# Masks at the end of the scores, fewer parts of the weighted values, and the value bias moved to ScalarE's copy

## The chip, the cores and the metric

The kernel runs on 8 cores of one Trainium2 chip. Each core takes one of the four sequences and one half of the 16 heads and of the output rows; the cores exchange nothing while they run. The time of a run is that of the slowest core, in microseconds.

## The reference

One transformer layer on `x` of shape (4, 1024, 128): causal attention with 16 heads of 64, a residual and a layer norm, then a mixture of experts (16 experts, 2 of them per token, hidden width 64, and two shared ones), a residual and a second layer norm. The reference reshapes `z` from (b, h, s, dh) to (b, s, h·dh) without a transpose, so an output row needs one head alone, and a core with 8 heads makes the 512 output rows of its half.

```python
q = jnp.einsum('bse,hde->bhsd', x, Wq) + bq[None, :, None, :]
k = jnp.einsum('bse,hde->bhsd', x, Wk) + bk[None, :, None, :]
v = jnp.einsum('bse,hde->bhsd', x, Wv) + bv[None, :, None, :]
scores = jnp.einsum('bhsd,bhtd->bhst', q, k) / scale        # scale = sqrt(64)
scores = jnp.where(causal[None, None], -jnp.inf, scores)
att = jax.nn.softmax(scores, axis=-1) / scale
z = jnp.einsum('bhst,bhtd->bhsd', att, v)
z = z.reshape(b, s, h * dh)
return z @ proj
```

Each row of `att` sums to 1/8, because the softmax is divided by `scale` again.

## The kernel before

**Turns.** A core works on 4 pairs of heads (`n`), 8 query tiles of 128 rows in each (`qt`). A step `g = 8n + qt` is one query tile of a pair, and a turn is one head of a step, so there are 64 turns: turn `t` is head `t % 2` of step `t // 2`. Every engine runs through the turns in a loop written by hand (TensorE L687 to L700, ScalarE L818 to L836, VectorE L1020 to L1045), and semaphores alone tie them together. In turn `t` TensorE does, in this order: the transposes of turn `t - 4`, the scores of turn `t`, the part of the weighted values that the table `V_AT` names, what the table `M_AT` names (projections of the next pair, values, the output projection and others, all through the one PSUM bank `ps_m`), and, where `late` is true (L688, turns 17, 33 and 49), the scores only now.

**Scores.** `scores_of_head` (L526) handles query tiles 4 to 7. The keys are cut in two: one half of the array's rows (partitions 0 to 63) multiplies the first `keys_below` keys into one PSUM bank, the other half (partitions 64 to 127) the rest into the next bank, and the two run side by side. To have each head's data on both halves of the partitions, `kq` is a copy of `qk` with the heads swapped, made by DMA. The precision comes from three products (high by high, high by low, low by high), and the causal mask is added by two small bf16 matmuls (`hide_future`, L499), one with 64 columns and one with 128, after the first and after the second product, both on the second half of the rows. `keys_below` gives that half 64 keys fewer than the other (288 and 352 for tile 4), but for tile 7, where each has 512. `scores_of_pair` (L506) handles tiles 0 to 3 with a head on each half of the rows, and its masks fall on both halves.

**Softmax.** VectorE takes the row maximum (L873), ScalarE the exponential with its row sum (L771), VectorE the reciprocal (L879), GpSimd scales (L340), TensorE transposes four turns later (L573), and ScalarE and VectorE each copy one half out of PSUM (`copy_probs`, L746 and L748). Scores of turn `t` go where those of turn `t - 2` lay, so TensorE waits for the exponential of turn `t - 2` (L512, L534).

**Weighted values.** A group `gm = 4n + m` is two query tiles, 2m+2 tiles of keys. `V_AT` spreads it over three turns from `4·gm + 8` on, whatever m is; for m = 0, with two tiles of keys, the first of the three parts is empty. ScalarE's `take_z` (L775) copies the finished group to `zt` in the turn of the last part. For m = 0 it also waits until the four DMAs that carry the pair before from `zt` to `zs` have landed (`z_moved`, L780), since it overwrites `zt`. SyncE issues these four (L322) once the last group of a pair is copied.

**Values and their bias.** `values(t)` (L492) makes 128 rows of V for all 8 heads at once, in turns 0 to 6, in the banks `ps_z` and `ps_m` by turns; VectorE adds the bias, which is a [128, 512] tile loaded by DMA, while it copies them out (L869).

**ScalarE's order in a turn** is: copy of the transposes of turn `t - 4`, exponential of turn `t - 1`, high part of a projection, `take_z`, silu. An engine carries out its instructions in the order written.

## Time and profile before

| | us |
|---|---|
| Median of three runs | 197.54 |
| Lowest and highest | 195.96, 197.97 |
| Profiled execution, whole | 196.09 |
| Its span (core 0, the slowest) | 194.5 |
| Spans of the 8 cores | 189.0 to 194.5 |
| Granted clock, core 0, in the page's 40 slices | 0.6 from 24.3 to 34.0 and from 126.4 to 136.2 us; else 0.7 or 0.9 and more |

The span runs from a core's first to its last instruction, and the execution is 1.6 us longer. All rows below are of that one execution. TensorE's busy time is modelled, since matmuls overlap; what counts for it is the distance from one start to the next. "Idle before" in brackets is how long the engine had stood still, and the name behind the arrow is what released it.

### The profile page before, as it was taken

The numbers are of one execution on the slowest core, as the hardware profiler recorded it, in microseconds if no ns is written. First come the engines' busy times: TensorE is split into PE (matmuls) and PEld (weight loads), VectorE is DVE, ScalarE is ACT, GpSimd is POOL, SyncE is SP. The second block draws the span as 40 slices with busy tenths as digits, with TensorE's granted clock in tenths as the row PEclk, the third lists the DMA queues.
The fourth block names the chain that finished last, engine by engine and source line by source line (L and its number), as shares of the span: only waits on it lengthen the run. The fifth ranks groups of instructions, "written<-read, shape, count | busy, mean of one in ns | idle before, by whom it ended". The sixth has DMA issues, their size and how long they took to land.

```text
span 194.5 us, 5359 instructions; the slowest of 8 cores (189.0 to 194.5 us)
## 1 busy us (share of the span) xinstructions
PE 174.0 (89%) x1668; PEld 124.1 (64%) x1668; DVE 121.6 (63%) x316; ACT 103.0 (53%) x244; POOL 82.7 (42%) x126
## 2 busy tenths in 40 slices
PE   6599889999998999999899999889986899988780
PEld 2366466666755866765586676467754679978570
DVE  0478843886656778664767867565594336626773
ACT  0744453877638558673756865564565624335200
POOL 7398221454453544423253478876388000100033
PEclk9979966999999999999999999966999999999998
DMA  5999940400814400090440018040000004000000
GB/s 99 238 284 200 210 151 2 108 3 3 186 33 110 110 3 0 17 202 3 110 113 0 0 34 185 5 110 3 2 0 3 0 3 108 2 3 0 0 29 27
DMA packets 15322, 13.12 MB, mean 67 GB/s; under 512 B 9280, under 2 KB 11200, under 8 KB 15296
## 3 DMA queue, kind: packets, MB, share of 16 engines
q1 hardware_dynamic: 15008, 12.53, 27.5%
q8 instruction: 14, 0.23, 0.5%
q10 hardware_dynamic: 288, 0.27, 0.5%
q14 instruction: 12, 0.10, 0.2%
HBM read 4.14 MB, written 0.26 MB: 23 GB/s over the span
## 4 chain that ended last, share of the span: by engine, by line
PE 68%; issue 8%; DMA 8%; ACT 7%; DVE 6%; POOL 2%; POOLq 0%; DVEq 0%; SPq 0%; ACTq 0%
PE ps_z L593 17%; PE ps_s L540 14%; PE ps_t L573 11%; DMA kq<-qk 6%; PE ps_s L460 5%; PE ps_s L516 5%; PE ps_m L460 5%; PE ps_m L605 4%; ACT probs L771 3%; DMA raw<-w_qk 2%; POOL rstd L430 1%; PE ps_s L503 1%; PE ps_t L679 1%; PE ps_t L476 1%; ACT pt L746 1%
## 5 line engine op out<-in xcount | busy, mean ns | idle before, releaser
L340 POOL TENSOR_SCALAR probs<-probs,rinv 128x128 f32<-128x128 f32 (+7 forms) x64 | 47.7, 746 | 64.5 <-DVE rinv L879 64.1
L873 DVE TENSOR_REDUCE negmax<-ps_s 128x1 f32<-128x128 f32 (+7 forms) x64 | 48.2, 753 | 23.4 <-PE ps_s L540 14.8
L771 ACT ACTIVATE probs<-ps_s,negmax 128x128 f32<-128x128 f32 (+7 forms) x64 | 47.6, 744 | 6.9 <-DVE negmax L873 6.3
L593 PE MATMUL ps_z<-pt,v 128*64 128x256 f32 (+1 forms) x320 | 41.4, 379 | 0.2 <-DVE pt L748 0.2
L746 ACT COPY pt<-ps_t 128x384 f32<-128x384 f32 (+5 forms) x48 | 23.0, 478 | 29.5 <-PE ps_t L573 28.8
L540 PE MATMUL ps_s<-qk 64*128 64x352 f32 (+4 forms) x96 | 33.2, 438 | 4.4 <-ACT probs L771 3.4
L748 DVE COPY pt<-ps_t 128x384 f32<-128x384 f32 (+5 forms) x48 | 26.6, 553 | 12.9 <-PE ps_t L573 12.5
L540 PE MATMUL ps_s<-kq 64*128 64x352 f32 (+4 forms) x96 | 33.3, 441 | 0.0
L573 PEld LDWEIGHTS ps_t<-ident,probs 64*128 64x128 f32 x576 | 23.4, 142 | 12.8 <-issue 12.2
L573 PE MATMUL ps_t<-ident,probs 64*128 64x64 f32 x576 | 29.8, 234 | 1.6 <-DVE pt L748 1.3
L593 PEld LDWEIGHTS ps_z<-pt,v 128*64 128x64 f32 x320 | 20.0, 138 | 12.3 <-issue 5.7
L540 PEld LDWEIGHTS ps_s<-qk 64*128 64x128 f32 x96 | 18.9, 212 | 8.2 <-issue 8.0
L503 PE MATMUL ps_s<-hide 64*128 64x64 bf16 (+1 forms) x128 | 23.5, 221 | 0.0
L540 PEld LDWEIGHTS ps_s<-kq 64*128 64x128 f32 x96 | 19.0, 213 | 0.3
L516 PE MATMUL ps_s<-qk 64*128 64x128 f32 (+3 forms) x96 | 18.0, 396 | 0.0
L427 POOL TENSOR_TENSOR veps<-mv,epst 128x1 f32<-128x1 f32 x8 | 1.5, 190 | 37.6 <-DVE mv L891 19.5
L460 PE MATMUL ps_m<-split 128*128 128x512 f32 x48 | 15.9, 440 | 0.8 <-DVE v L869 0.7
L460 PE MATMUL ps_s<-xn,split 128*128 128x256 f32 x108 | 15.2, 287 | 0.6 <-DVE probs L972 0.6
L516 PEld LDWEIGHTS ps_s<-qk 64*128 64x128 f32 x96 | 11.9, 196 | 4.3 <-issue 4.0
L460 PEld LDWEIGHTS ps_s<-xn,split 128*128 128x128 f32 x108 | 13.6, 188 | 1.4 <-issue 1.1
L503 PEld LDWEIGHTS ps_s<-hide 64*128 64x128 bf16 x128 | 10.6, 97 | 5.7 <-issue 2.7
L784 ACT COPY zt<-ps_z 128x256 f32<-128x256 f32 x16 | 5.9, 371 | 14.1 <-PE ps_z L593 14.1
(124 smaller groups left out, 210.9 us busy)
## 6 DMA issues: line engine op xcount, KB each, us to landing
kq<-qk SPq DMA_DIRECT2D x8, 512.0 KB, 6.4
kq<-qk SPq DMA_DIRECT2D x8, 256.0 KB, 3.9
zs<-zt SPq DMA_DIRECT2D x16, 128.0 KB, 2.4
raw<-w_gate_up SPq DMA_DIRECT2D x2, 512.0 KB, 6.8
pw<-proj SPq DMA_DIRECT2D x1, 512.0 KB, 9.1
wd<-w_down SPq DMA_DIRECT2D x1, 512.0 KB, 8.4
raw<-w_qk SPq DMA_DIRECT2D x1, 384.0 KB, 7.9
raw<-xT ACTq DMA_DIRECT2D x1, 256.0 KB, 3.7
```

What stands on the lines that cost most here:

```text
L340: nc.gpsimd.tensor_scalar(row, row, rinv[:, h, g % RING:g % RING + 1], SCALE, ALU.mult, ALU.mult).then_inc(probs_done, 1)
L460: last = nc.tensor.matmul(bank, a[x], b[y], start=i == 0, stop=i == 2 and not open_end)
L503: nc.tensor.matmul(tile[:, first:P], hide[rows, version, 0, :], hide[rows, version, 1, first:P], start=False, stop=False)
L516: last = nc.tensor.matmul(score_tile(g, h), x[rows[h], 0, qt * P:(qt + 1) * P], y[rows[h], 1, 0:w], start=i == 0, stop=i == 2)
L540: last = nc.tensor.matmul(score_tile(g, h)[:, keys[s]], source[s][rows[s], x, 0, qt * P:(qt + 1) * P], source[s][rows[s], y, 1, keys[s]], ...
L573: last = nc.tensor.transpose(ps_t[:, half, at:at + DH], probs[rows, head, g % RING, kt * P:(kt + 1) * P], ident[rows, rows])
L593: last = nc.tensor.matmul(ps_z[h * DH:(h + 1) * DH, i0 * P:2 * P], v[:, kt, cols], pt[:, h, gm % 2, kt, i0:2, :].rearrange("p i q -> p (i ...
L605: last = nc.tensor.matmul(ps_m[:, 0:E], zs[:, q].rearrange("p h r -> p (h r)"), pw[:, q, :], start=q == 0, stop=q == HP - 1)
L746: nc.scalar.copy(dst, src).then_inc(evac_act, 1)
L748: nc.vector.tensor_copy(dst, src).then_inc(evac_dve, 1)
L771: nc.scalar.activation(probs[:, h, g % RING, 0:w], score_tile(g, h), ACT.Exp, bias=negmax[:, h, g % RING:g % RING + 1], accum_out=rowsum[: ...
L873: nc.vector.tensor_reduce(negmax[:, h, g % RING:g % RING + 1], score_tile(g, h), AX.X, ALU.max, negate=True).then_inc(max_done, 1)
```

## The change

1. **Masks.** In both score functions the two masks come after all three products, next to each other, and the last of them signals `scores_done`. `keys_below` now cuts the keys in equal halves. Widths of the masks are as before.
2. **Parts.** The weighted values of m = 0 are one part, those of m = 1 are two, the others stay at three. A group with fewer parts is finished one or two turns earlier, and `take_z` moves with it.
3. **Late turns.** Turns 8, 24, 40 and 56 (the first of tile 4 of each pair) now do their scores last, as turns 17, 33 and 49 do.
4. **Values.** ScalarE copies the values, at the head of its turn; VectorE no longer does. The bias is added to z by `take_z`, as `bvs`, one number per partition, which is the bias times 1/8. It is loaded as a [128, 4] tile on ScalarE's queue, behind `bqk`; the [128, 512] load on SyncE's queue is gone. VectorE gets one small scaling.
5. **Weights.** The transpose of the routing weights (`wT`) moves from turn 64 to turn 66.
6. Semaphores: the values have their own (`v_freed`), and the other uses of `ps_m` are counted without them (`FREED_OF`). `sg`'s two buffers get a tile of their own (`sgs`).

```diff
-V_PARTS = 3
+V_PARTS = [1, 2, 3, 3]
-WEIGHTS_TURN = TURNS
+WEIGHTS_TURN = TURNS + 2
 for _gm in range(GROUPS - 1):
-    for _part in range(V_PARTS):
+    for _part in range(V_PARTS[_gm % MT]):
         V_AT.setdefault(min(4 * _gm + V_LAG + _part, TURNS + 1), []).append((_gm, _part))
+FREED_OF = {use: sum(u[0] != "v" for u in M_USES[:i]) for i, use in enumerate(M_USES)}
...
-        bv = sb("bv", [P, HCOLS])
+        sgs = sb("sgs", [P, 2 * CHUNK])
+        bv = sb("bv", [P, NPAIR])
+        bvs = sb("bvs", [P, NPAIR])
...
         def keys_below(g):
-            return min((g % QT + 1) * DH + 32, BANK)
+            return (g % QT + 1) * DH
...
-                sp.dma_start(bv[:, :], d["b_v"]).then_inc(bv_in, 16)
...
                     first = 0 if half == version else DH
-                    nc.tensor.matmul(tile[:, first:P], hide[rows, version, 0, :], hide[rows, version, 1, first:P],
-                                     start=False, stop=False)
+                    last = nc.tensor.matmul(tile[:, first:P], hide[rows, version, 0, :], hide[rows, version, 1, first:P],
+                                            start=False, stop=version == 1)
+                    if version == 1:
+                        last.then_inc(scores_done, 1)
...
                     for i, (x, y) in enumerate(((0, 0), (0, 1), (1, 0))):
                         for s in range(2):
-                            last = nc.tensor.matmul(score_tile(g, h)[:, keys[s]],
-                                                    source[s][rows[s], x, 0, qt * P:(qt + 1) * P],
-                                                    source[s][rows[s], y, 1, keys[s]],
-                                                    start=i == 0, stop=i == 2)
-                        if i < 2:
-                            hide_future(score_tile(g, h)[:, w - P:w], 1, i)
-                    last.then_inc(scores_done, 1)
+                            nc.tensor.matmul(score_tile(g, h)[:, keys[s]],
+                                             source[s][rows[s], x, 0, qt * P:(qt + 1) * P],
+                                             source[s][rows[s], y, 1, keys[s]],
+                                             start=i == 0, stop=i == 2 and s == 0)
+                    for version in range(2):
+                        hide_future(score_tile(g, h)[:, w - P:w], 1, version)
...
-                    late = 1 < turn < TURNS and turn % (2 * QT) == 1
+                    late = 1 < turn < TURNS and turn % (2 * QT) in (1, QT)
...
+                def take_values(t):
+                    act.wait_ge(m_filled, M_OF["v", t] + 1)
+                    nc.scalar.copy(v[:, t, :], v_bank(t)).then_inc(v_freed, 1)
...
                 def take_z(gm):
                     n, m = divmod(gm, MT)
                     act.wait_ge(pv_done, gm + 1)
                     if m == 0:
                         at_least(act, z_moved, n * 64)
...
-                    nc.scalar.copy(dst, src).then_inc(z_done, 1)
+                    if gm == 0:
+                        act.wait_ge(scaled, 2)
+                    nc.scalar.activation(dst, src, ACT.Identity, bias=bvs[:, n:n + 1]).then_inc(z_done, 1)
...
+                act.dma_start(bv[:, :], d["b_v"]).then_inc(bias_in, 16)
...
-                act.wait_ge(bias_in, 16)
+                act.wait_ge(bias_in, 32)
...
                 for turn in range(LAST_TURN):
+                    for use in M_AT.get(turn - 1, ()):
+                        if use[0] == "v":
+                            take_values(use[1])
                     if turn >= T_LAG:
                         copy_probs(act, True, *divmod(turn - T_LAG, 2))
...
                     for gm, part in V_AT.get(turn, ()):
-                        if part == V_PARTS - 1:
+                        if part == V_PARTS[gm % MT] - 1:
                             take_z(gm)
...
-                def take_values(t):
-                    dve.wait_ge(m_filled, M_OF["v", t] + 1)
-                    if t == 0:
-                        dve.wait_ge(bv_in, 16)
-                    nc.vector.tensor_tensor(v[:, t, :], v_bank(t), bv[:, :], ALU.add).then_inc(m_freed, 1)
...
+                        nc.vector.tensor_scalar(bvs[:, :], bv[:, :], SCALE, None, ALU.mult).then_inc(scaled, 1)
```

**ScalarE around turn 24.** Here the second pair passes from tile 3 (512 keys) to tile 4 (640 keys). Before, from `take_z` of the first pair's last group (`zt<-ps_z`, turn 22) to that of the second pair's first group (turn 26); `probs<-ps_s` is an exponential, `pt<-ps_t` a copy of transposes:

```order
L784 COPY zt<-ps_z 128x16x16 [waits pv_done]
L746 COPY pt<-ps_t 128x2x2x64 [waits t_done,pv_done]
L771 ACTIVATE probs,rowsum<-ps_s,negmax 128x512 [waits max_done,t_done]
L762 ACTIVATE qk<-ps_m,bqk 128x512 [waits m_filled]
L771 ACTIVATE probs,rowsum<-ps_s,negmax 128x512 [waits max_done,t_done]
L746 COPY pt<-ps_t 128x2x3x64 [waits t_done,pv_done]
L771 ACTIVATE probs,rowsum<-ps_s,negmax 128x640 [waits max_done,t_done] x2
L784 COPY zt<-ps_z 128x16x16 [waits pv_done,z_moved]
```

With the change, the same stretch:

```order
L793 ACTIVATE zt<-ps_z,bvs 128x16x16 [waits pv_done]
L749 COPY pt<-ps_t 128x2x2x64 [waits t_done,pv_done]
L774 ACTIVATE probs,rowsum<-ps_s,negmax 128x512 [waits max_done,t_done]
L765 ACTIVATE qk<-ps_m,bqk 128x512 [waits m_filled]
L774 ACTIVATE probs,rowsum<-ps_s,negmax 128x512 [waits max_done,t_done]
L793 ACTIVATE zt<-ps_z,bvs 128x16x16 [waits pv_done,z_moved]
L749 COPY pt<-ps_t 128x2x3x64 [waits t_done,pv_done]
L774 ACTIVATE probs,rowsum<-ps_s,negmax 128x640 [waits max_done,t_done] x2
```

The `take_z` that waits for `z_moved` stood behind both exponentials of 640 keys and now stands ahead of both, and ahead of the copy of the transposes of turn 21. The same happens in turns 40 and 56. In turn 8 there is no pair before, and no such wait.

**TensorE in turns 23 to 25.** Before, from the projection (`ps_m<-split`, turn 23) over the scores of turn 24 to the transposes of turn 21, which stand in turn 25:

```order
L460 MATMUL ps_m<-split 128x512 [waits m_freed]
L460 MATMUL ps_m<-split 128x512 x2
L540 MATMUL ps_s<-qk 128x352 [waits probs_done,exp_done,m_freed,swapped]
L540 MATMUL ps_s<-kq 128x288
L503 MATMUL ps_s<-hide 128x64
L540 MATMUL ps_s<-qk 128x352
L540 MATMUL ps_s<-kq 128x288
L503 MATMUL ps_s<-hide 128x128
L540 MATMUL ps_s<-qk 128x352
L540 MATMUL ps_s<-kq 128x288
L573 MATMUL ps_t<-ident,probs 128x64 [waits evac_act,evac_dve,z_done,probs_done]
L573 MATMUL ps_t<-ident,probs 128x64 x11
```

With the change:

```order
L462 MATMUL ps_m<-split 128x512 [waits m_freed]
L462 MATMUL ps_m<-split 128x512 x2
L594 MATMUL ps_z<-pt,v 64x256 [waits probs_done,evac_act,evac_dve,z_done]
L594 MATMUL ps_z<-pt,v 64x256
L594 MATMUL ps_z<-pt,v 64x128 x2
L542 MATMUL ps_s<-qk 128x320 [waits exp_done,m_freed,swapped]
...
L542 MATMUL ps_s<-kq 128x320
L505 MATMUL ps_s<-hide 128x64
L505 MATMUL ps_s<-hide 128x128
L574 MATMUL ps_t<-ident,probs 128x64 [waits probs_done,evac_act,evac_dve]
L574 MATMUL ps_t<-ident,probs 128x64 x11
```

The weighted values of the pair's first group (`ps_z<-pt,v`, which stood in turns 25 and 26) now come ahead of the scores of turn 24, and the two masks stand at the scores' end.

**ScalarE in turns 0 to 6.** Before, the eight copies of the values were VectorE's. With the change ScalarE has them between its exponentials, which begin:

```order
L780 COPY v<-ps_z 128x512 [waits m_filled]
L774 ACTIVATE probs,rowsum<-ps_s,negmax 128x128 [waits max_done]
L780 COPY v<-ps_m 128x512 [waits m_filled]
L774 ACTIVATE probs,rowsum<-ps_s,negmax 128x128 [waits max_done]
L780 COPY v<-ps_z 128x512 [waits m_filled]
L774 ACTIVATE probs,rowsum<-ps_s,negmax 128x256 [waits max_done]
L780 COPY v<-ps_m 128x512 [waits m_filled]
L774 ACTIVATE probs,rowsum<-ps_s,negmax 128x256 [waits max_done]
L780 COPY v<-ps_z 128x512 [waits m_filled]
L749 COPY pt<-ps_t 128x2x64 [waits t_done]
L774 ACTIVATE probs,rowsum<-ps_s,negmax 128x384 [waits max_done]
```

Five of the eight copies (`v<-ps_z` and `v<-ps_m`, 512 columns each) stand in these rows; the other three follow in turns 6 and 7.

## Rows read from the trace of the kernel before

**Rows 1.** Page, part 4: the chain that ended last, by engine.
```profile
PE 68%; issue 8%; DMA 8%; ACT 7%; DVE 6%; POOL 2%; POOLq 0%; DVEq 0%; SPq 0%; ACTq 0%
```

**Rows 2.** Cores: span and mean granted TensorE clock.
```profile
core 0: 194.5 us, clock 0.952
...
core 5: 189.0 us, clock 0.998
core 6: 193.6 us, clock 0.964
```

**Rows 3.** Timeline of TensorE, core 0, scores of turn 31: start, us, what.
```profile
75.52 0.47 PE L540 MATMUL ps_s<-qk 64*128 64x512 f32 x1
75.83 0.38 PE L540 MATMUL ps_s<-kq 64*128 64x512 f32 x1
75.83 0.20 PE L503 MATMUL ps_s<-hide 64*128 64x64 bf16 x1
75.87 0.47 PE L540 MATMUL ps_s<-qk 64*128 64x512 f32 x1
76.05 0.39 PE L540 MATMUL ps_s<-kq 64*128 64x512 f32 x1
...
76.23 0.48 PE L540 MATMUL ps_s<-qk 64*128 64x512 f32 x1
76.64 0.96 PE L460 MATMUL ps_m<-split 128*128 128x512 f32 x3
```

**Rows 4.** Chain in order of time, core 0: start, us, what (merged).
```profile
64.25 0.37 PE ps_z L593 x4
64.62 0.64 PE ps_t L573 x16
...
69.48 0.58 PE ps_z L593 x4
...
78.79 1.01 PE ps_z L593 x8
```

**Rows 5.** Timeline, core 0, turns 23 to 27.
```profile
58.81 2.74 SPq L322 DMA_DIRECT2D zs<-zt  x4
...
60.22 0.39 PE L540 MATMUL ps_s<-qk 64*128 64x352 f32 x1 [0.65 <-ACT probs L771]
...
62.22 0.79 ACT L771 ACTIVATE probs<-ps_s,negmax 128x640 f32<-128x640 f32 x1
62.32 0.65 PE L593 MATMUL ps_z<-pt,v 128*64 128x256 f32 x4
...
63.25 0.42 PE L540 MATMUL ps_s<-qk 64*128 64x416 f32 x1 [0.27 <-ACT probs L771]
...
64.92 0.36 ACT L784 COPY zt<-ps_z 128x256 f32<-128x256 f32 x1
65.16 0.42 PE L540 MATMUL ps_s<-kq 64*128 64x416 f32 x1
```

**Rows 6.** Page, part 6: DMA issues, KB each, us from issue to landing.
```profile
zs<-zt SPq DMA_DIRECT2D x16, 128.0 KB, 2.4
```

**Rows 7.** Waits of TensorE, core 0, 115 to 145 us.
```profile
PE ps_s L540 <- ACT probs L771: 1.6, 1, 1.6
```

**Rows 8.** Windows, core 0: length, busy PE PEld DVE ACT POOL, clock, DMA share, GB/s.
```profile
12.00:25.50 13.50, 11.87 (x81) 7.51 (x81) 10.82 (x27) 6.44 (x20) 8.47 (x10) 0.99 1.05 226
...
129.00:130.00 1.00, 1.00 (x7) 0.65 (x6) 0.73 (x4) 0.95 (x3) 0.74 (x2) 0.50 0.63 160
```

**Rows 9.** Timeline of TensorE, core 5: turns 7 and 10.
```profile
23.85 0.93 PE L460 MATMUL ps_m<-split 128*128 128x512 f32 x3 [0.66 <-DVE v L869]
...
28.92 0.45 PE L540 MATMUL ps_s<-qk 64*128 64x416 f32 x1
```

**Rows 10.** Groups by line, core 0: a 512-column ScalarE pass out of PSUM.
```profile
L762 ACT ACTIVATE qk<-ps_m,bqs 128x512 fp32r<-128x512 f32 x6 | 4.1, 687 | 2.9 <-PE ps_m L460 2.9
```

**Rows 11.** Timeline of TensorE, core 0, turn 8.
```profile
25.46 0.39 PE L540 MATMUL ps_s<-qk 64*128 64x352 f32 x1 [0.97 <-DMA kq<-qk]
```

More of the change, by code:

```diff
@@ L512, in scores_of_pair @@
                     at_least(pe, exp_done, 2 * g - 2 if qt > 0 else 2 * g + heads[-1] - 1)
[L513 removed]
+                    pe.wait_ge(m_freed, FREED_OF["qk", n, 1] + 1)
                     for i, (x, y) in enumerate(((hi, hi), (hi, lo), (lo, hi))):
                         for h in heads:
[L516 to L524 removed]
+                            nc.tensor.matmul(score_tile(g, h), x[rows[h], 0, qt * P:(qt + 1) * P],
+                                             y[rows[h], 1, 0:w], start=i == 0, stop=False)
+                    if g == 0:
+                        pe.wait_ge(consts, 1)
+                    for version in range(2):
+                        for h in heads:
+                            hide_future(score_tile(g, h)[:, w - P:w], h, version)
                 def scores_of_head(g, h):
@@ L586, in weighted_values @@
                         if n == 0:
-                            pe.wait_ge(m_freed, M_OF["v", QT - 1] + 1)
+                            pe.wait_ge(v_freed, QT)
                         at_least(pe, z_done, gm)
-                    for kt in range(part * (2 * m + 2) // V_PARTS, (part + 1) * (2 * m + 2) // V_PARTS):
+                    for kt in range(part * (2 * m + 2) // V_PARTS[m], (part + 1) * (2 * m + 2) // V_PARTS[m]):
                         i0 = max(kt - 2 * m, 0)
@@ L596, in weighted_values @@
                                                     start=kt == 0, stop=kt == 2 * m + 1)
-                    if part == V_PARTS - 1:
+                    if part == V_PARTS[m] - 1:
                         last.then_inc(pv_done, 1)
@@ L700, in _ @@
                         gate_up(FFN_TURNS.index(turn))
-                for part in range(V_PARTS):
+                for part in range(V_PARTS[-1]):
                     weighted_values(GROUPS - 1, part)
@@ L1020, in _ @@
                 for turn in range(LAST_TURN):
-                    for use in M_AT.get(turn - 1, ()):
-                        if use[0] == "v":
-                            take_values(use[1])
                     if turn >= T_LAG:
@@ L1114 @@
             "b_qk": qk_b[:, half].transpose(2, 0, 1),
-            "b_v": np.broadcast_to(v_b[half], (P, HCOLS)),
+            "b_v": v_b[half].T,
         }
```

42 lines of the change are left out of this document (17 added, 25 removed).

## The prediction

> **What bounds the kernel.** The chain of waits comes first: 68% of what ended last is TensorE, so an edit that shortens TensorE's stream counts and one on another engine mostly doesn't [rows 1]. The cores come next. They do equal work, yet their spans run from 189.0 to 194.5 us, and the order follows the granted clock: 0.998 on core 5, 0.964 on core 6 (193.6), 0.952 on core 0 (194.5) [rows 2]. The windows show the form it has: core 0 falls to 0.50 of full speed, 1.2 GHz, some time after TensorE had stood [rows 8]. It does so twice: behind the wait for `kq` at 25.46 [rows 11], and here at 129 us, behind 1.6 us of waiting for an exponential [rows 7]. The two stretches cost it 194.5 - 189.0 = 5.5 us against core 5; half of that each, less a part for the wait for `kq`, is some 2.5. Last, I read the timeline of the turns in which a pair goes from tile 3 to tile 4 (23 to 27, again 39 to 43 and 55 to 59), where TensorE waits twice on ScalarE, 0.65 and 0.27 us [rows 5]. I call them the seams.
>
> **Masks.** On the mask's half of the array a product starts at 75.52, its mask at 75.83, the next product at 75.87 and the last at 76.23; where no mask comes between, products are 0.22 us apart (75.83 to 76.05) [rows 3]. A mask between products thus costs 0.36 - 0.22 = 0.14, 0.10 of it before the mask starts. From the last product to the next work on the full array are 0.41 [rows 3]. With the masks last, the two gaps of 0.14 go, one entry of 0.10 comes back, then the step from mask to mask and 128 mask columns. The trace has no mask behind a mask. Nearest are the transposes, with small loads and 64 columns: 16 in 0.64 us over both halves, 0.08 for each on its half [rows 4]. I take 0.07 for the step (bf16 loads are lighter) and 0.05 for the columns, so a call saves 0.28 - 0.10 - 0.07 - 0.05 = 0.06 us, about 0.07 as the exit overlaps a little. It is between 0.14 (step and columns hidden) and -0.01 (the step costs 0.14, like a mask now). For tiles 4 to 6 the even cut takes back 3 times 32 columns, 0.04 at the 512 columns in 0.22 of rows 3, which leaves 0.03. There are 51 calls in the kernel, 19 for pairs and 32 for heads, of which 24 are tiles 4 to 6: 27 x 0.07 + 24 x 0.03 = 2.6 us, of which I count nine tenths, **-2.3**, as TensorE is nearly always busy; the bounds make +1.2 to -5.6.
>
> The Trainium skill says in "TensorE: Matmul & The Clock Gate", section LDWEIGHTS, that loading weights takes 1/1.2 ns per column whatever the rows, 107 ns for 128. By it, an estimate, a mask behind a mask costs 0.04 more than I took and the term is some 1.9 us smaller; the transposes' 0.08 per load speaks against it.
>
> **Parts.** A part with 4 instructions takes 0.58, one with 8 takes 1.01 [rows 4], so each has 2 x 0.58 - 1.01 = 0.15 that doesn't depend on its length. Groups with m = 1 lose one part in each of 4 pairs, on the path: **-0.6**. For m = 0 the work moves to the seam, below.
>
> **Start.** ScalarE gains 8 copies of 0.69 [rows 10], 5.5 us, in a stretch of 13.5 us in which it is busy 6.4 [rows 8]. 11.9 fits, though barely. Carried on turn by turn with these durations, the copies free `ps_z` and `ps_m` in time until value tile 7, and TensorE's projection of turn 7 starts near 23.55 and not 23.85, where it waits 0.66 for VectorE today [rows 9]. The weighted values then fill the time in which turn 8's exponential is awaited, and turn 10 comes near 28.2 and not 28.92 [rows 9]: **-0.7**. It is between -1.3 (the 0.66 gone and as much again in turns 8 to 10) and +1.2 (twice the 0.66, if ScalarE's own small waits add up and the values queue behind them). The bias's 256 KB less at 226 GB/s [rows 8] lets `kq` land 1.1 us earlier, more than the 0.97 that core 0 stands for it [rows 11]; other cores don't wait there, so I count nothing and keep 1 us for the range. The added [128, 4] load lands like `bqk` before its first user; nothing. The move of `wT` I set at nothing too: two small matmuls (16 take 0.64 [rows 4]) change place, and the work behind them waits for the same release of `ps_m`. The bias in `take_z` is one operand more to the same copy; nothing.
>
> **The seams.** Here the change adds a wait. `take_z` of a pair's first group waits until the four DMAs of the pair before have landed. They are issued from 58.81 on for 2.74 us, so the last starts near 60.95, and with 2.4 to landing [rows 6] it is there at 63.35. Today that `take_z` runs at 64.92, after both exponentials of 640 keys, and waits for nothing [rows 5]. With the change it stands in ScalarE's order ahead of the copy of turn 21's transposes and of the exponential of turn 24, which runs at 62.22 today [rows 5]. ScalarE stands with it until 63.4; then come 0.36 for it and 0.5 for the copy of 384 columns (512 take 0.69 [rows 10]), and the exponential starts at 64.2, **2.0 us late**. The scores of turn 26 wait for that one: from its start to theirs are 1.03 (62.22 to 63.25), so they start at 65.25. From there to the scores of turn 27 are 1.91 today (63.25 to 65.16), less the 0.37 part between them that has moved away [rows 4]: 66.8 against 65.16. A seam costs **+1.6**. That holds in turns 24, 40 and 56, not in turn 8, where no pair comes before: **+4.8**. The weighted values ahead of the scores of turn 24 fill the 0.65 there, which gains nothing, as the DMAs' clock runs from the last `take_z` and not from TensorE. Bounds: 1.0 (masks and parts take some of it) to 2.1 for each seam.
>
> VectorE and SyncE have nothing in the seam that could let the exponential past, since ScalarE alone has it. Behind it also stands the exponential of turn 25, which follows at once and is in time for turn 27.
>
> **The clock.** Today TensorE goes from the scores of turn 25 to weighted values at 62.32 [rows 5]. Those have moved ahead of turn 24, so from there on it has nothing until 65.25: a hole of 3 us, three times, on all cores. Today's longest in a seam is 1.6 [rows 7], and core 0 fell to 1.2 GHz behind it [rows 8]; core 5 has no such fall [rows 2]. I take it that most cores fall behind a hole of 3. The slowest then has three stretches of 2.5 and, where TensorE waits in turn 64, a shorter one as core 6 has today (193.6 - 189.0 - 2.5, less its share of the start, some 1.3): 8.8 against 5.5 today, **+3.3**, between -2.5 (one stretch, as the wait for `kq` goes) and +6.5.
>
> The same page of the Trainium skill (Part 1, the HAM clock gate) has the low rate as the default that activity lifts. The row at 0.50 behind the wait agrees with it.
>
> **Sum.** -2.3 - 0.6 - 0.7 + 4.8 + 3.3 = +4.5, against the profiled execution of 196.09: 200.6, which I give as **200.4**. The median of the runs shown, 197.54, is 1.5 above that execution, so against it the change is 1.4% slower.
>
> **Rivals.**
> - *The wait is hidden, and the change does what it says.* If the DMAs land before `take_z` needs them, the seam's 1.6 go and the parts of m = 0 give 0.2 each. It needs a landing 2 us earlier than rows 5 and 6 make it; nothing in the trace shows that. 196.1 - 3.6 - 0.6 - about 1 for the clock, as the hole before turn 56 is filled: 190.9. The masks at their good end would bring the time near it too. This one ends on the other side; it decides from a landing before 61.4.
> - *The wait is there, and the clock isn't worse.* The slowest core has two stretches as now: 196.1 - 3.6 + 4.8 = 197.3. For it: core 5 has the same work and the same seams, and kept 0.998 [rows 2].
> - *The masks cost.* If a load for bf16 behind bf16 is as bare as behind a product, the term is +1.2 and not -2.3: 204. Against it are the transposes.
> - *ScalarE bounds the start.* +1.2 in place of -0.7: 202.3. It decides if value tile 5 is copied after 21.9.
>
> **How the numbers follow.** Forecast 0.50, wait without clock 0.20, change as it says 0.17, masks 0.06, start 0.07. About 1% is what a measurement of this kernel can tell from no change. Above 1%, taken against 196 to 197.5, are most of the forecast, masks and start, and little of the second case: 0.55. The second case and the forecast's low end are within 1%: 0.25. The rest, 0.20, is faster. The range leaves out most of the first rival and the highest sums: 194.5 to 204. The forecast's own range is 197.5 to 203.5.
>
> **What would show it.** Of the profile after: `take_z` with a wait on `zs<-zt` of some 2 us in turns 24, 40 and 56, and a wait of TensorE for the exponential of 2.5 to 3 us behind it; the clock near 0.5 after each on most cores; between seams, calls of tile 7 near 1.05 us from first start to next work and not 1.12 (75.52 to 76.64); parts of m = 1 as two of 1.0; TensorE's turn 10 before 28.5 on an undisturbed core. I am wrong if `take_z` of turn 24 doesn't wait, or if TensorE has other work in the hole.

## The result, and the profile after

The kernel with the change takes **202.26 us** (median of four runs, 202.15 to 202.38), the one before 197.75 (four runs, 195.96 to 199.34). The ratio is 1.0228, its 95% interval 1.0204 to 1.0253: slower by 2.3%, inside the range that was given, on the side that was given the most chance. The profiled execution took 202.16 us. In some executions of any kernel one die shows a lower clock and the time is some per cent longer; the ratios leave these out and the medians keep them, and of the kernel before in the last four experiments the ratios have only two executions left, of 195.25 us each.

The page of the profile after: span, busy time by engine, granted clock in 40 slices, chain by engine, and the DMAs of `zt` with their time to landing.

```profile
span 200.6 us, 5361 instructions; the slowest of 8 cores (198.6 to 200.6 us)
...
PE 169.4 (84%) x1668; PEld 125.1 (62%) x1668; DVE 118.5 (59%) x309; ACT 107.4 (54%) x252; POOL 83.0 (41%) x126
...
PEclk9999999999995799999859999995799999999999
...
PE 62%; ACT 8%; DMA 8%; issue 8%; DVE 6%; SPq 4%; POOL 1%; ACTq 0%; POOLq 0%; DVEq 0%
...
zs<-zt SPq DMA_DIRECT2D x16, 128.0 KB, 2.9
```

TensorE's share of the chain fell from the 68% of [rows 1] to 62%; SyncE's issuing, 0% before, has 4%. There are three stretches of low clock now, some 38 us apart, as the seams are. The cores, which before lay between 189.0 and 194.5 us [rows 2], are close together, and none kept its clock:

```profile
core 0: 199.5 us, clock 0.933
...
core 2: 200.6 us, clock 0.949
...
core 5: 198.7 us, clock 0.942
```

The waits of core 2 (engine and what waited, line, what released it: us in total, times, longest) have two entries that the kernel before did not have or had small. There TensorE's longest wait for an exponential was 1.6 us [rows 7].

```profile
PE ps_s L542 <- ACT probs L774: 12.9, 7, 4.7
...
ACT zt L793 <- DMA zs<-zt: 10.0, 3, 4.1
```

The timeline of core 2 shows the first seam, which before ran as in [rows 5] (start, us, engine, what; in brackets the idle time before and its releaser):

```profile
55.03 2.65 SPq L324 DMA_DIRECT2D zs<-zt  x4
...
58.28 0.26 PE L505 MATMUL ps_s<-hide 64*128 64x64 bf16 x2
...
60.06 0.47 ACT L793 ACTIVATE zt<-ps_z,bvs 128x256 f32<-128x256 f32 x1 [2.68 <-DMA zs<-zt]
60.43 0.47 ACT L749 COPY pt<-ps_t 128x384 f32<-128x384 f32 x1
60.79 0.81 ACT L774 ACTIVATE probs<-ps_s,negmax 128x640 f32<-128x640 f32 x1
...
61.83 0.65 PE L542 MATMUL ps_s<-qk 64*128 64x384 f32 x1 [3.29 <-ACT probs L774]
```

It is to be read from the bottom up. TensorE ends turn 25's masks near 58.5 and stands until 61.83, because the exponential of turn 24 starts only at 60.79, 1.04 before the scores that follow, nearly the distance of 1.03 in [rows 5]. It starts late because ScalarE stood 2.68 us on `take_z`, for transfers that were issued from 55.03 on. The order of the instructions fixes that: everything ScalarE has behind `take_z` waits with it. The product at 61.83 takes 0.65 us for 384 columns, where 416 took 0.42 in [rows 5]: the clock has already fallen. In the second seam the same is larger (in the third, at 137.86, TensorE waits 3.59):

```profile
92.88 4.12 SPq L324 DMA_DIRECT2D zs<-zt  x4
...
99.10 0.47 ACT L793 ACTIVATE zt<-ps_z,bvs 128x256 f32<-128x256 f32 x1 [4.08 <-DMA zs<-zt]
...
100.87 0.66 PE L542 MATMUL ps_s<-qk 64*128 64x384 f32 x1 [4.68 <-ACT probs L774]
```

Windows of core 2 (length, busy PE, PEld, DVE, ACT, POOL, clock, DMA share, GB/s), behind the first seam and behind the second:

```profile
66.00:67.00 1.00, 1.00 (x6) 1.00 (x6) 0.59 (x2) 0.00 (x0) 0.21 (x1) 0.50 0.00 0
68.00:69.00 1.00, 1.00 (x18) 0.88 (x18) 0.00 (x0) 0.00 (x0) 0.00 (x0) 1.00 0.00 0
...
103.00:104.00 1.00, 1.00 (x10) 0.80 (x7) 1.00 (x3) 0.61 (x2) 0.28 (x1) 0.50 0.05 16
```

In each TensorE is busy for the whole microsecond and does 6 to 10 instructions at 0.50, 1.2 GHz, against 18 at 1.00; the instructions differ in kind, so the counts only hint at the price. All eight cores have a stretch of 3 us with a mean of 0.50 to 0.61 behind the first and the second seam, and a fall behind the third. Behind turn 64 none falls.

### The profile page after: what moved, and what is told of

Its sections match the earlier page's. It is cut to its first block, busy times and chain, and to the rows that moved or that the text cites. A ratio compares the mean times of both kernels' runs of the same rounds, so it can differ in the third digit from the quotient of the medians.

```text
span 200.6 us, 5361 instructions; the slowest of 8 cores (198.6 to 200.6 us)
## 1 busy us (share of the span) xinstructions
PE 169.4 (84%) x1668; PEld 125.1 (62%) x1668; DVE 118.5 (59%) x309; ACT 107.4 (54%) x252; POOL 83.0 (41%) x126
## 4 chain that ended last, share of the span: by engine, by line
PE 62%; ACT 8%; DMA 8%; issue 8%; DVE 6%; SPq 4%; POOL 1%; ACTq 0%; POOLq 0%; DVEq 0%
PE ps_z L594 16%; PE ps_t L574 9%; PE ps_s L542 8%; DMA zs<-zt 6%; PE ps_m L462 6%; PE ps_s L520 6%; PE ps_m L606 5%; SPq L324 4%; ACT probs L774 4%; PE ps_t L682 2%; PE ps_s L462 2%; PE ps_s L505 2%; ACT zt L793 2%; PE ps_z L462 2%; DMA raw<-w_qk 2%
## 5 line engine op out<-in xcount | busy, mean ns | idle before, releaser
L594 PE MATMUL ps_z<-pt,v 128*64 128x256 f32 (+1 forms) x320 | 38.4, 368 | 1.2 <-DVE pt L751 1.2
L542 PE MATMUL ps_s<-qk 64*128 64x320 f32 (+3 forms) x96 | 29.4, 417 | 11.6 <-ACT probs L774 11.6
L574 PEld LDWEIGHTS ps_t<-ident,probs 64*128 64x128 f32 x576 | 25.1, 145 | 12.6 <-issue 11.6
L542 PE MATMUL ps_s<-kq 64*128 64x320 f32 (+3 forms) x96 | 29.2, 415 | 1.4 <-ACT probs L774 1.3
L542 PEld LDWEIGHTS ps_s<-qk 64*128 64x128 f32 x96 | 17.3, 212 | 13.1 <-issue 13.0
L793 ACT ACTIVATE zt<-ps_z,bvs 128x256 f32<-128x256 f32 x16 | 7.6, 474 | 20.4 <-PE ps_z L594 10.2
L886 DVE RECIPROCAL rinv<-rowsum 128x1 f32<-128x1 f32 x64 | 10.1, 158 | 13.7 <-ACT probs L774 12.9
L505 PE MATMUL ps_s<-hide 64*128 64x128 bf16 (+1 forms) x128 | 14.0, 216 | 0.0
L520 PE MATMUL ps_s<-qk 64*128 64x128 f32 (+3 forms) x96 | 13.7, 355 | 0.1
L774 ACT ACTIVATION_READ_ACCUMULATOR probs<-ps_s,negmax 128x1 f32 x64 | 13.0, 204 | 0.0
```

The source lines that it names most:

```text
L505: last = nc.tensor.matmul(tile[:, first:P], hide[rows, version, 0, :], hide[rows, version, 1, first:P], start=False, stop=version == 1)
L520: nc.tensor.matmul(score_tile(g, h), x[rows[h], 0, qt * P:(qt + 1) * P], y[rows[h], 1, 0:w], start=i == 0, stop=False)
L542: nc.tensor.matmul(score_tile(g, h)[:, keys[s]], source[s][rows[s], x, 0, qt * P:(qt + 1) * P], source[s][rows[s], y, 1, keys[s]], start=i ...
L574: last = nc.tensor.transpose(ps_t[:, half, at:at + DH], probs[rows, head, g % RING, kt * P:(kt + 1) * P], ident[rows, rows])
L594: last = nc.tensor.matmul(ps_z[h * DH:(h + 1) * DH, i0 * P:2 * P], v[:, kt, cols], pt[:, h, gm % 2, kt, i0:2, :].rearrange("p i q -> p (i ...
L774: nc.scalar.activation(probs[:, h, g % RING, 0:w], score_tile(g, h), ACT.Exp, bias=negmax[:, h, g % RING:g % RING + 1], accum_out=rowsum[: ...
```

## The experiments

In each experiment the kernel before ran on the same chip as the kernel tried; medians of it were 196.3 us (13 runs) in the first four, 196.67 (7) in the next four and 200.97 (11) in the last four, which ran on another chip. Beside medians I read the cores whose clock was close to 1.000, since these show a kernel's time without the low clock: 189.0 us for the kernel before [rows 2].

The spans of such cores still differ by when their inputs land. A closer reading leaves that out: the time from the start of turn 10's scores to the end of the span, on cores whose clock doesn't fall between turn 10 and 178 us. It is 160.0 to 160.1 us on all four such cores of the kernel before, and within a kernel such cores agree to 0.3 us in every experiment that has them but the one with the filled hole (163.7 to 164.6). I call it the time behind turn 10.

### Take the wait away: `take_z` later, and `zt` twice

The first kernel leaves the change as it is but puts `take_z` of m = 0 two turns later in ScalarE's order, where it stood before. The second leaves it early and gives `zt` two buffers.

```diff
-                        if part == V_PARTS[gm % MT] - 1:
+                        if part == V_PARTS[gm % MT] - 1 and gm % MT > 0:
+                            take_z(gm)
+                    for gm, part in V_AT.get(turn - 2, ()):
+                        if gm % MT == 0:
                             take_z(gm)
```

> The changed kernel, but take_z of a pair's first group (m = 0) stands two turns later in ScalarE's order (turns 10, 26, 42, 58), where it stood before; all else as changed. Seam theory (ScalarE stands behind the landing of zs<-zt, and everything queued behind it is late): the waits of TensorE of 3 to 5 us for the exponential of turn 24, 40 and 56 shrink to about 1 us, the clock stays at 1.00 there on most cores, and the time falls from 202.3 by 3 x 2 to 3 x 3 us of waiting and some 5 us of clock, to 187 to 192. Rival (the moved weighted values and late turns cost the time, or the masks): the time stays above 198.

> The changed kernel with two zt buffers, used by the pairs in turn, so that take_z stays early but waits for the DMAs of the pair before last, which are long there; sg's two buffers lie in parts of v that are done with, to make room. Seam theory: what costs is the wait for the DMAs alone, so the time equals that of e1 within 1 us. Rival (the early place of take_z in ScalarE's order costs by itself, 0.47 us ahead of the exponential in three turns): 1 to 2 us above e1.

Measured: **191.0** us, ratio to the kernel before 0.971 (0.9617 to 0.9804), and **190.5**, 0.9726 (0.9667 to 0.9786). Either way of taking the wait out gives the same, also behind turn 10 (157.9 and 158.0), so it is the wait, and neither the place of `take_z` nor the buffer. The rest of the change, taken together, is a gain; the wait costs 202.3 - 191.0 = 11.3 us and turns it into a loss. The two kernels were measured at different times: by their ratios, 1.0228 and 0.971, the wait costs some 10. In the first, the waits of core 4, the slowest, have no entry of `zt` for the DMA, and TensorE's largest are:

```profile
PE ps_s L542 <- ACT probs L774: 4.9, 8, 1.1
PE ps_s L542 <- DMA kq<-qk: 2.4, 1, 2.4
```

### Fill the hole: what is the clock's share?

The change with its wait, but eleven bf16 matmuls of zeros into `ps_m` (whose result nobody reads) after the scores of turns 25, 41 and 57.

```diff
+                    if turn in (25, 41, 57):
+                        pe.wait_ge(m_freed, sum(u[0] != "v" for t in range(turn + 1) for u in M_AT[t]) + 4)
+                        for _ in range(FILL):
+                            nc.tensor.matmul(ps_m[:, :], zeros[:, 0:P], zeros[:, :], start=True, stop=True)
```

> The changed kernel with 11 bf16 matmuls of 512 columns into the idle bank ps_m after the scores of turns 25, 41 and 57, some 2.4 us of TensorE's waiting time in each; the wait itself stays, the extra products are used by nothing. If the low clock that follows the holes is a cost of its own (some 1.8 us for each of three stretches), the clock stays at 1.00 after the seams and the time falls by 4 to 6 us, to 196.5 to 198.5. If the clock fell for another reason, or low clock hides in other waits, it stays within 1 us of 202.3.

Measured: **195.5** us, 0.9971 (0.9933 to 1.0009). From the page, and from the waits of its slowest core, 7:

```profile
PEclk9999999999999999999999999999999999999999
...
ACT zt L798 <- DMA zs<-zt: 9.5, 3, 3.7
```

ScalarE still waits 9.5 us for the transfers, and the clock no longer falls. So of the 11.3 us, 202.3 - 195.5 = **6.7 are the clock** and 195.5 - 191.0 = **4.5 the wait itself**. On cores at full clock the wait comes out larger: the slowest core here has 193.6 us at 0.998, a core of the kernel without the wait 187.0 at 1.000, and behind turn 10 the eight cores have a median of 164.3 against 157.9. That is one execution; over all runs that the ratios count, cores at 0.998 and more have a median of 192.5 (20 cores) against 187.3 (4), 5.2 apart. The trace puts the filler at 59.50 to 62.04 in the first seam, with 0.16 us of waiting left before the scores (1.16 and 1.10 in the other two); it delayed nothing there.

### The masks alone

The kernel before with the masks last and the equal cut, then the same with the old cut.

```diff
-            return min((g % QT + 1) * DH + 32, BANK)
+            return (g % QT + 1) * DH
...
-                        if i < 2:
-                            hide_future(score_tile(g, h)[:, w - P:w], 1, i)
-                    last.then_inc(scores_done, 1)
+                    for version in range(2):
+                        hide_future(score_tile(g, h)[:, w - P:w], 1, version)
```

> The kernel before with the masks at the end and the even cut of the keys alone. The prediction's term was -2.3 us (ratio 0.988), bounds +1.2 to -5.6. After the change a call of 512 keys at full clock takes 0.97 to 0.99 us from first start to the next work, and not 1.12 to 1.15, which points to 0.15 for each of 51 calls, 6 to 7 us of TensorE's time: I expect 191.5 to 195. If other engines take over as the bound, the time stays at 195 to 197 though the calls are shorter.

> The kernel before with the masks at the end, but with its own uneven cut of the keys (32 keys more on the half without masks). The prediction took 0.04 us for each of 24 calls of tiles 4 to 6 as the price of the even cut, so by it this kernel is 1 us faster than e4 (189.6), at 188.7. If the masks run beside the transposes that follow, which start on the free half at once, the even cut costs nothing and saves 32 columns of each product on the longer half, so this kernel is the slower one, by up to 1 us.

Measured: **189.6** us, 0.9715 (0.9603 to 0.9827), and 190.6, 0.9727 (0.9613 to 0.9842). The masks bring -6.7 us, nearly three times the -2.3 forecast and beyond its better bound of -5.6. Two cores of the first show how that is made up:

```profile
core 1: 188.5 us, clock 0.981
...
core 6: 184.8 us, clock 0.999
```

Core against core at full clock it is 189.0 - 184.8 = 4.2, inside the bounds, and 160.1 - 156.2 = 3.9 behind turn 10. The rest is clock: the slowest core lay 5.5 us above core 5 before, and lies 3.7 above core 6 here. The clock doesn't fall less often here. In either execution the eight cores have six falls between 20 and 170 us, but before, cores 0 and 6 had two each, and here no core has more than one. Whether that is the masks or chance, no run here tells. The two cuts can't be told apart by these medians. Behind turn 10 they can: 156.2 with the equal cut, 155.7 with the old one, on four cores each.

### The values, and the parts

The kernel before with the masks last and the values and their bias on ScalarE (parts, late turns and weights as before); then with the masks last, all parts and late turns as in the change, `take_z` of m = 0 at its old place, and the values on VectorE.

The first, against the kernel with the change:

```diff
-V_PARTS = [1, 2, 3, 3]
+V_PARTS = [3, 3, 3, 3]
-WEIGHTS_TURN = TURNS + 2
+WEIGHTS_TURN = TURNS
...
-                    late = 1 < turn < TURNS and turn % (2 * QT) in (1, QT)
+                    late = 1 < turn < TURNS and turn % (2 * QT) == 1
```

The second, against the kernel with the masks alone; its `take_z` is that of the first experiment:

```diff
-V_PARTS = 3
+V_PARTS = [1, 2, 3, 3]
...
-                    late = 1 < turn < TURNS and turn % (2 * QT) == 1
+                    late = 1 < turn < TURNS and turn % (2 * QT) in (1, QT)
```

> The kernel before with the masks at the end, the values copied by ScalarE and the bias in take_z; parts, late turns and the place of the routing weights as before, so no take_z waits for the DMAs. Against e4 (189.6): the prediction's term for the start was -0.7, bounds -1.3 to +1.2. After the change take_z takes 0.47 us and not 0.37, 16 times, and ScalarE's queue is fuller: if that counts, 190 to 191; if the start's gain stands, 189.

> The kernel before with the masks at the end, parts [1, 2, 3, 3] and the late turns 8, 24, 40 and 56, but take_z of m = 0 at its old place; values and bias as before. By the prediction's terms -0.6 for m = 1 and about -0.6 for m = 0 against e4: 188.4. Rival: the trace of the changed kernel shows TensorE waiting 0.51 and 0.31 us for ScalarE in turns 30 and 31, behind the take_z of m = 1 that moved there, so the parts save nothing: 189.5 to 190.5.

Measured: **190.6** us, 0.9739 (0.9661 to 0.9816), and **192.0**, 0.9794 (0.97 to 0.9888). Against the masks alone the values are +1.0 by medians, +0.4 by a core at full clock (185.2 against 184.8) and +0.5 behind turn 10 (156.7 against 156.2, four cores each, whose ranges don't meet), a small loss where I had a gain. The parts are +2.4 by medians and +1.7 behind turn 10, again where I had a gain. So I gave m = 1 its three parts back in the kernel with the late `take_z`:

```diff
-V_PARTS = [1, 2, 3, 3]
+V_PARTS = [1, 3, 3, 3]
```

> e1 with three parts again for m = 1. If the earlier take_z of m = 1 is what TensorE waits for in turns 30 and 31, this kernel equals e1 (191.0) or is up to 1 us faster though it has four parts more; if the parts' fixed 0.15 counts as predicted, it is 0.6 us slower.

Measured: **188.2** us, 0.961 (0.9519 to 0.97), so that two parts for m = 1 cost 2.8 us by medians, 187.0 - 184.8 = 2.2 on a core at full clock, one of each kernel, and 157.9 - 156.0 = 1.9 behind turn 10. The timeline of TensorE shows it, turns 30 and 31 of core 1 with two parts:

```profile
70.93 0.26 PE L505 MATMUL ps_s<-hide 64*128 64x64 bf16 x2
71.69 0.59 PE L574 MATMUL ps_t<-ident,probs 64*128 64x64 f32 x12 [0.50 <-ACT pt L749]
72.59 0.47 PE L542 MATMUL ps_s<-kq 64*128 64x512 f32 x1 [0.31 <-ACT probs L774]
```

and of core 3 with three:

```profile
69.56 0.26 PE L505 MATMUL ps_s<-hide 64*128 64x64 bf16 x2
69.74 0.87 PE L594 MATMUL ps_z<-pt,v 128*64 128x256 f32 x8
70.55 0.59 PE L574 MATMUL ps_t<-ident,probs 64*128 64x64 f32 x12
70.94 0.47 PE L542 MATMUL ps_s<-kq 64*128 64x512 f32 x1
```

With three, the last part stands between the scores of turn 30 and the transposes, and covers 0.8 us. With two, turn 30 has no weighted values, and TensorE waits 0.50 and 0.31 for ScalarE, which has `take_z` ahead of that copy now. From masks to masks (turn 30 to 31) are 2.47 us with two (70.93 to 73.40) and 2.17 with three (69.56 to 71.73). From the masks of turn 28 to those behind turn 31 are 9.78 us with two (65.63 to 75.41) and 9.03 with three (64.88 to 73.91), and the next pair loses 0.75 again. The third part and the old place of that `take_z` came back together, so these runs don't tell what each is worth alone.

### The seam alone, in the kernel before

The kernel before, with only m = 0 in one part, its late turns and the early `take_z` that comes of it.

```diff
-V_PARTS = 3
+V_PARTS = [1, 3, 3, 3]
...
-                    late = 1 < turn < TURNS and turn % (2 * QT) == 1
+                    late = 1 < turn < TURNS and turn % (2 * QT) in (1, QT)
```

> The kernel before with the weighted values of m = 0 in one part (the others in three), the late turns 8, 24, 40 and 56, and take_z of m = 0 moving with them, ahead of the exponentials; masks, cut, values, bias and routing weights as before. This is the forecast's mechanism without the edits that gain: the prediction's terms are +4.8 for the waits and +3.3 for the clock. From e1 against the changed kernel (191.0 against 202.3) the pair is worth 11 us. I expect 204 to 208 by the runs, 204.2 by the prediction's own terms; under 200 would mean that the masks are part of the loss.

Measured: **205.9** us, 1.05 (1.04 to 1.0601). This part of the change alone costs about 5%, and its wait is there without masks, values or bias. Waits of core 0:

```profile
PE ps_s L540 <- ACT probs L771: 8.3, 4, 2.7
...
ACT zt L784 <- DMA zs<-zt: 7.1, 3, 2.6
```

They are smaller than in the changed kernel, 2.4 us for a seam and not 3.3. That leads to the transfers; DMA to landing of `zs`, lowest, median, highest, first here (core 2) and then in the kernel with masks and values (core 2):

```profile
DMA to landing us min/median/max: 2.4/2.4/2.7
```

```profile
DMA to landing us min/median/max: 2.6/2.9/3.2
```

On every core the median is 2.4 in all six kernels with the values on VectorE, and 2.9 to 3.0 in all eight with the values edit, where the highest reaches 4.5. Single issues on SyncE reach 2.5 us there; in the six they stay under 0.94, but for one of 1.7. Smaller waits did not make this kernel cheaper: it is 10.6 us above the kernel before, and two of its cores, 0 and 7, have a fourth fall behind turn 64, near 160 us, which the changed kernel did not have.

### The best of it

The kernel with the late `take_z` and three parts for m = 1, with the old uneven cut, and with `wT` back in turn 64:

```diff
-            return (g % QT + 1) * DH
+            return min((g % QT + 1) * DH + 32, BANK)
```

```diff
-WEIGHTS_TURN = TURNS + 2
+WEIGHTS_TURN = TURNS
```

> e8 with the uneven cut of the keys. e5 against e4 left the cut open (190.6 against 189.6 by median, while spans of cores at full clock were 0.5 shorter). If the masks run beside the next transposes, the uneven cut costs 24 x 0.04 = 1 us: 189. If they hold up what follows, it gains 1 us: 187.

> e8 with the transpose of the routing weights back in turn 64. The prediction set this edit at nothing. If it is nothing, 188.2 within 0.5; if the first gate and up products came earlier by the 0.38 us that the two matmuls took ahead of them, up to 0.5 us slower.

Measured: **187.1** us (186.12 to 188.21), 0.9592 (0.9532 to 0.9652), and 188.5, 0.9665 (0.9584 to 0.9746), against 188.2 with neither. The first is the fastest of all, 4.1% below the kernel before. The 188.2 was measured on another chip, and the intervals of the three ratios overlap, so the medians settle neither question. The time behind turn 10, which is the same 160.1 us for the kernel before on one chip and the kernel of the next experiment on the other, settles both: 155.6 with the old cut (seven cores, 155.4 to 155.7), 156.0 with neither (six cores, all within 0.1) and 156.7 with `wT` in turn 64 (seven cores, 156.6 to 156.8). The even cut costs 0.4 us, as 0.5 in the pair with the masks alone, and the move of `wT` gains 0.7. What in turn 64 costs the 0.7 is open.

### Fill the hole of the kernel before

Six matmuls of zeros at the end of turn 55, ahead of the wait of 1.6 us in [rows 7].

```diff
+                    if turn == 55:
+                        pe.wait_ge(m_freed, sum(len(M_AT[t]) for t in range(turn + 1)) + 4)
+                        for _ in range(6):
+                            nc.tensor.matmul(ps_m[:, :], zeros[:, 0:P], zeros[:, :], start=True, stop=True)
```

> The kernel before with 6 bf16 matmuls of 512 columns into the idle bank ps_m at the end of turn 55, some 1.3 us in the 1.6 us for which TensorE waits ahead of the scores of turn 56; their results are used by nothing. Theory: the low clock at 126 to 136 us on the slowest cores of the kernel before is the answer to this hole. Then no core shows a low clock from 126 to 140 us and the time is 2 to 3 us shorter, 193.5 to 194.5. Rival: the clock falls for another reason, and the time stays at 196 to 197.

Measured: 196.64 us in four runs (192.44 to 198.76), with no ratio that would hold, so the time is left open. The trace, of one execution, says more. Windows of core 7:

```profile
129.00:132.00 3.00, 3.00 (x40) 2.42 (x38) 2.45 (x8) 2.43 (x6) 2.77 (x5) 1.00 0.00 0
147.00:150.00 3.00, 3.00 (x18) 1.59 (x16) 0.95 (x2) 1.43 (x3) 0.00 (x0) 0.50 0.00 0
```

No core falls between 126 and 140 us, where three did before. But cores 0, 1, 3, 4 and 7 fall behind the waits of turn 64, where only two, 4 and 6, did before. On cores 0 and 3 the fall is one hole later than it was; on 1 and 7, which had none, it is new. Where the clock falls nowhere, the time behind turn 10 is 160.1 us as before, so the filler itself costs nothing. In the kernel before, the trace has the wait of 1.6 us on all eight cores, and three of them fell: a hole of this size does not decide it alone.

## Why the prediction was right, and where it was not

The time, 202.26 against 200.4, came from errors that partly cancelled, and that it lies so close is luck: the masks gained 1.9 us more than forecast and the clock cost 1.8 less, while the values, the two parts of m = 1 and the waits cost 5.7 more. Spans of profiled executions give the ladder; each step is one pair of kernels, taken core against core where the clock is near 1.000, so a few tenths of each are the cores' own differences. The fourth column has the same steps by the time behind turn 10, a median of the cores without a fall (in the last step of all eight); it misses what an edit does in the start.

| Step | Forecast | Measured, span | Measured, behind turn 10 | From |
|---|---|---|---|---|
| Kernel before, core at full clock | 189.0 | 189.0 | 160.1 | [rows 2] |
| Masks and cut | -2.3 | -4.2 | -3.9 | masks alone |
| Values and their bias | -0.7 | +0.4 | +0.5 | masks and values |
| One part for m = 0, late turn, `wT` | 0 | -0.4 | -0.7 | to three parts of m = 1 |
| Two parts for m = 1 | -0.6 | +2.2 | +1.9 | two against three parts |
| The wait in three seams | +4.8 | +6.6 | +6.4 | hole filled, against `take_z` later |
| Clock | +8.8 | +7.0 | +7.1 | after, against hole filled |
| Sum | 199.0 | 200.6 | 171.4 | |

- **The seams: right in mechanism, too small in size.** `take_z` waits in turns 24, 40 and 56, the exponential behind it is late, and TensorE stands, as the step had it. Each seam was sized at 1.6; it is 2.2 and 2.1 by the row above, 1.7 by the cores at full clock of all runs, and 1.5 by medians. The term that was mis-sized is `take_z`'s wait of some 2 us, and in it the landing, for which I carried the 2.4 of [rows 6] over. Where it is 2.4, in the seam alone, the waits are 2.4 on the mean. With the values edit it is 2.9 and more, in the second seam the issuing takes 4.12 and not 2.74 [rows 5], and the waits of core 2 are 2.68, 4.08 and 3.2. TensorE's waits were to be 2.5 to 3 us; they are 3.29, 4.68 and 3.59.
- **The clock: right, a little too large.** Most cores were to fall behind a hole of 3 us; all eight did, in all three seams. Three falls cost 6.7 by medians and 7.0 on the slowest core, 2.3 each where I had 2.5. The shorter fourth in turn 64 did not come. Set against the 5.5 that the kernel before loses, the term is +1.5 and not +3.3. The Trainium skill, in "TensorE: Matmul & The Clock Gate", Part 1 (The HAM clock gate), has the low rate as the state that activity lifts; matmuls of zeros, which are activity and no work, took all three falls away, so the traces agree.
- **The masks: the step that failed most.** For a call I had 0.07 us. Turn 31 of the changed kernel, core 2 (with the rows of the mask's half):

```profile
76.50 0.47 PE L542 MATMUL ps_s<-kq 64*128 64x512 f32 x1 [0.31 <-ACT probs L774]
...
77.08 0.39 PE L542 MATMUL ps_s<-qk 64*128 64x512 f32 x1
77.31 0.26 PE L505 MATMUL ps_s<-hide 64*128 64x64 bf16 x2
77.50 0.73 PE L462 MATMUL ps_m<-split 128*128 128x512 f32 x2
```

From first start to next work are 1.00 us, 1.12 in [rows 3], and 1.05 forecast: 0.12 a call. From the last product's start (77.08) to the full array are 0.42 with both masks between, 0.41 in [rows 3] with none: the masks vanish in the way out, of which I let almost nothing go. A call for a pair of 512 keys goes from 1.16 to 0.99. The step that failed is the "0.28 - 0.10 - 0.07 - 0.05": step from mask to mask, columns and exit overlap. That a mask behind a mask costs 0.04 more, as the estimate from the Trainium skill, "TensorE: Matmul & The Clock Gate", section LDWEIGHTS, had it, is spoken against: two of them with their exit fit into 0.19. The other 2.5 us of the measured -6.7 come with the clock, which the step did not have at all. The even cut's 0.04 for 24 calls, 1.0, is twice the 0.4 to 0.5 measured.
- **Parts of m = 1: wrong in sign.** The fixed 0.15 a part was saved, and the parts are 0.8 to 1.1 us for 8 instructions as foreseen. But the third part stood where TensorE now waits twice, with `take_z` a turn earlier beside it. I had costed the work and not what stands around it; [rows 5] already show TensorE waiting for ScalarE in the turns that have little of its own.
- **Start: right in sign, about half its size, and outweighed later.** From the first value tile to turn 10's scores are 15.95 to 16.12 us before (the seven cores without a long wait for `kq`), 15.37 to 15.94 with the masks alone (six cores) and 15.23 to 15.47 with masks and values (all eight): the values gain some 0.4 of the 0.7 here. The rows below give 15.68 and 15.47 for core 7 of the two. Behind turn 10 the same edit costs 0.5 (185.8 - 29.65 = 156.15 against 185.2 - 28.50 = 156.70), which the prediction did not have. The copies out of PSUM are cheaper than assumed, 0.59 and not 0.69.

```profile
core 7: 185.8 us, clock 0.995
...
13.97 0.96 PE L460 MATMUL ps_z<-split 128*128 128x512 f32 x3
...
29.65 0.44 PE L540 MATMUL ps_s<-qk 64*128 64x384 f32 x1
```

```profile
core 7: 185.2 us, clock 1.000
...
13.03 0.96 PE L462 MATMUL ps_z<-split 128*128 128x512 f32 x3
...
28.50 0.44 PE L542 MATMUL ps_s<-qk 64*128 64x384 f32 x1
```

In the changed kernel turn 7's projection waits 0.54 us where 0.66 stood in [rows 9], and at turn 9 a wait of 0.71 is new, for VectorE's part of a projection. The scores of turn 10 start at 28.54 on core 5, not before 28.5:

```profile
23.41 0.93 PE L462 MATMUL ps_m<-split 128*128 128x512 f32 x3 [0.54 <-ACT v L780]
...
27.68 0.94 PE L462 MATMUL ps_m<-split 128*128 128x512 f32 x3 [0.71 <-DVE qk L870]
28.54 0.44 PE L542 MATMUL ps_s<-qk 64*128 64x384 f32 x1
```

- **Bias in `take_z`: set at nothing, and probably not nothing.** The copy goes from the 0.36 of [rows 5] to 0.47. That is 16 x 0.11 = 1.8 us of ScalarE, of which only those ahead of something that is waited for lie on the path. The values' copies end by turn 7, so behind turn 10 this bias and the slower landing of `zs` are what is left of the edit to account for the +0.5 there. No run has the bias alone, so that is argued and not shown.

```profile
L793 ACT ACTIVATE zt<-ps_z,bvs 128x256 f32<-128x256 f32 x16 | 7.6, 474 | 20.4 <-PE ps_z L594 10.2 <-DMA zs<-zt 10.0
```

- **`kq`: nothing, as forecast; `wT`: not nothing.** `kq` still keeps the slowest core 2.4 us in the kernel with the late `take_z`, so the earlier landing did not end that wait. The prediction has it that other cores than 0 don't wait for `kq`; cores 4 and 6 did in that trace, 0.5 and 0.7 us, on which no term rests. The move of `wT`, set at nothing with the reason that the work behind waits for the same release, gains 0.7, all that its row in the ladder has.
- **The rivals.** A hidden wait is out: `take_z` shows it in three turns. A wait without the clock is out: filling the hole gains 6.7 us. Masks that cost are out by the masks alone. A start bound by ScalarE is out: the start gains. The first rival's 190.9, the change without its wait, is what the run without it measured (191.0), but with gains and losses that it did not have.

## What to carry to other kernels

Before moving an instruction earlier on an in-order engine, look at what it waits for and at what stands behind it: a copy of 0.47 us, moved two turns ahead, cost 11 us here because an exponential stood in its shadow. When work is made shorter or is bundled, ask which waits it was covering; one part of 0.8 us between two waits, with the place of `take_z` that went with it, was worth more than the 0.15 that its absence saved. And where cores of equal work differ by their clock, read the cores at full clock for what an edit does, and the slowest for what its holes do.

## What the runs showed of the hardware that I had not expected

- **The low clock behind a hole can cost more than the wait in it.** Three holes of 3.3 to 4.7 us on core 2 cost 4.5 us of waiting by medians (up to 6.6 by single cores), and 6.7 us of low clock behind them. TensorE on zeros in the hole brings the 6.7 back. Holes of this size were followed by a fall on all eight cores; the hole of 1.6 us in the kernel before stood on all eight, and three fell. When it was filled, in one execution none fell there, but five fell behind the waits of turn 64, some 15 us later, where two had.
- **Transfers that no edit touched got slower.** The four DMAs of `zs` read and write the same amount from the same queue; with the values edit they land in 2.9 us, not 2.4, on every core of each of eight kernels, and are at times issued over 2 us long. The transfers of `kq`, with longer rows, keep their lowest, 3.1 to 3.3. The edit adds two small tiles (16 bytes in each partition each) ahead of `zt` and `zs`, so that these lie elsewhere. The Trainium skill, in "DMA: Bandwidth & Descriptors", section How a descriptor splits into AXI transactions, says that a descriptor whose start isn't a multiple of 256 B also fetches the bytes below it. Rows of 256 B that begin elsewhere in such a block could so cost more; no run here moved `zt` alone, and the cause is open.
- **Two small bf16 masks in a row are cheap.** With their exit to the full array they take 0.18 to 0.19 us, no more than the exit without them; one between two fp32 products cost 0.14 beyond the products' own step [rows 3].
